# A graph, attention and mixture-of-experts block: how edge tiles are buffered, how tokens get their expert places, and in which order the tables are written

**Profiler page.** One profiled execution on the slowest core, in us unless ns is written; L12 is line 12 of the kernel. 1 busy time (PEld: TensorE's weight loads), 2 busy tenths in 40 slices (PEclk: granted clock), 3 DMA queues, 4 the chain that ended last, 5 costly groups with the idle time before them and its releaser, 6 DMA issues. The chain is left out here.

```text
span 2802.6 us, 36158 instructions
## 1 busy us (share of the span) xinstructions
PE 2582.9 (92%) x13712; PEld 1673.2 (60%) x13712; DVE 1115.7 (40%) x2349; ACT 576.3 (21%) x1082; POOL 447.5 (16%) x390
## 2 busy tenths in 40 slices
PE   5787998999999999998999998999999769999998
PEld 4566764555554444443655558756955358887786
DVE  7788206000046565653423237304732322322232
ACT  1111102211102333333221013202400112222222
POOL 0000000000004666667000000000000012222222
PEclk7888999999999999999999999999999879999999
DMA  2000202111000000101210202000000755225444
GB/s 80 1 1 12 57 1 61 42 58 33 12 0 1 1 1 1 34 1 29 56 34 29 79 22 58 18 0 9 20 1 23 265 196 185 96 90 179 176 178 152
DMA packets 55245, 160.44 MB, mean 57 GB/s; under 512 B 12822, under 2 KB 38929, under 8 KB 52081
## 3 DMA queue, kind: packets, MB, share of 16 engines
q1 hardware_dynamic: 44268, 90.96, 9.2%
q0 software_dynamic: 10864, 67.91, 8.3%
HBM read 124.97 MB, written 37.39 MB: 58 GB/s over the span
## 5 line engine op out<-in xcount | busy, mean ns | idle before, releaser
L603 PE MATMUL job_banks<-F,weights 128*128 128x417 f32 (+1 forms) x1056 | 380.5, 523 | 15.5 <-DMA weights<-in_m_w 5.8
L603 PEld LDWEIGHTS job_banks<-F,weights 128*128 128x128 f32 x1056 | 203.3, 193 | 190.6 <-issue 181.0
L1729 DVE TENSOR_REDUCE R<-job_banks 125x1 f32<-125x417 f32 x360 | 194.3, 586 | 146.2 <-PE job_banks L917 145.5
L787 PE MATMUL job_banks<-hstage 125*128 125x100 bf16 x2160 | 154.7, 234 | 58.2 <-DVE hstage L1593 52.9
L917 PE MATMUL job_banks<-R,F 64*125 64x417 f32 x720 | 168.1, 546 | 23.2 <-DVE R L1762 11.0
L787 PEld LDWEIGHTS job_banks<-hstage 125*128 125x128 bf16 x2160 | 125.9, 113 | 82.5 <-DVE hstage L1593 81.7
L603 PE MATMUL job_banks<-R,F 125*128 125x417 f32 (+1 forms) x444 | 158.6, 512 | 1.8 <-ACT F L1166 1.2
L951 PE MATMUL job_banks<-F,R 64*125 64x417 f32 x720 | 157.6, 514 | 1.8 <-DVE R L1729 1.8
L1130 PEld LDWEIGHTS job_banks<-kstage,R 128*128 128x128 f32 x1344 | 155.0, 195 | 5.0 <-DVE kstage L2024 1.5
L1130 PE MATMUL job_banks<-kstage,R 128*128 128x128 f32 x1344 | 155.2, 278 | 1.1 <-DVE kstage L2024 1.1
L1070 PE MATMUL job_banks<-weights,F 128*125 128x192 f32 x800 | 147.5, 332 | 6.0 <-DMA TC<-in_gat_w 4.8
(11 more groups left out here) (372 smaller groups left out, 3526.6 us busy)
## 6 DMA issues: line engine op xcount, KB each, us to landing
R<-in_down SPq DMA_DIRECT2D x4, 3072.0 KB, 11.0
R<-in_up SPq DMA_DIRECT2D x4, 3072.0 KB, 18.4
F<-in_down SPq DMA_DIRECT2D x4, 3072.0 KB, 11.7
F<-in_up SPq DMA_DIRECT2D x4, 3072.0 KB, 19.3
weights<-in_wqkv SPq DMA_DIRECT2D x12, 384.0 KB, 3.0
R<-in_gat_wt POOLq DMA_DIRECT2D x1, 4608.0 KB, 14.8
X<-in_x SPq DMA_DIRECT2D x1, 3750.0 KB
x_dram<-X POOLq DMA_DIRECT2D x1, 3750.0 KB, 20.2
```

Of the source, the lines that this page charges most:

```text
L603: mm = nc.tensor.matmul(jp[s][0:m, c, 0:n], lhs(s, k), rhs(k, at, n), start=(k == 0), stop=(k == kts - 1))
L787: mm = nc.tensor.matmul(sets[b % 2][:, k, 0:4 * PER], hot_src[s][:, k * TL:k * TL + P], hot_dst[s].rearrange("p q d -> p (q d)"), start=Fa ...
L1729: V.tensor_reduce(peaks[:, t, h, c:c + 1], banks[0:TL, bank + h, 0:CW], AX.X, ALU.max).then_inc(S["turn_used"], 1)
```

**Starting point.**

| | us |
|---|---|
| median of 3 runs | 2803.48 (2803.11 to 2805.05) |
| profiled execution, its time | 2804.4 |
| profiled execution, its span | 2802.6 |
| PE busy | 2582.9 (92%) |
| DVE busy | 1115.7 (40%) |
| ACT busy | 576.3 (21%) |
| POOL busy | 447.5 (16%) |

**Computes.**

```python
x = x + _L0_gnn_ref(_layernorm(x), edge_index, edge_weight, ...)  # Wd/Wu bottleneck, then two _gcn
x = x + _L0_ffn_ref(_layernorm(x)[None], ...)[0]                  # attention, MLP
x = x + _L1_gnn_ref(_layernorm(x), edge_index, ...)               # two GAT layers
x = x + _L1_ffn_ref(_layernorm(x)[None], ...)[0]                  # experts

def _gcn(x, W, b, row, col, ew):
    x = x @ W
    deg = jax.ops.segment_sum(ew, col, num_segments=n) + 1.0
    dinv = jax.lax.rsqrt(deg)
    agg = jax.ops.segment_sum((dinv[row] * ew * dinv[col])[:, None] * x[row], col, num_segments=n)
    return agg + (dinv * dinv)[:, None] * x + b

# _L1_ffn_ref
logits = _gelu(x @ w1 + b1) @ w2 + b2
routing = jax.nn.softmax(logits, axis=-1)
topv, topi = jax.lax.top_k(routing, 2)
sparse = jnp.sum(jax.nn.one_hot(topi, 8) * topv[..., None], axis=-2)
sparse = sparse / (jnp.sum(sparse, axis=-1, keepdims=True) + 1e-8)
z = _gelu(jnp.einsum('bsh,ehd->bsed', x, down_w) + down_b)
moe_out = jnp.einsum('bseh,bse->bsh', jnp.einsum('bsed,edh->bseh', z, up_w), sparse)
return _layer_norm(x + moe_out, gamma, beta)
```

**Change tried.** Four hot tiles are in flight in the bucket loop where there were two, and a turn makes four tiles; a bucket's range is therefore rounded up to a multiple of four tiles. ScalarE writes the ten normalized rows in the loop that VectorE wrote. The logits are summed straight into rows of tokens by 30 small matmuls, most of them placed among the matmuls of the last job ahead of them. The two experts are chosen from the logits and not from the softmax, and the places are found with one scan, one table, and an integer shift and mask. TensorE reads four of the nine slot bounds ahead of the matmul of the lists and five behind it. The stream table is written from the queue of SyncE where GpSimd's had it, and the base table and expert 1's weights are started behind the first gather; the gates go ahead of them. The first gather takes its list without a copy. In the loop over slots the table of the square root is loaded ahead of the wait for its input.

```diff
-PAD = ET + 1
+PAD = ET + 3
+TURN = 4
...
                 sp.wait_ge(S["stream_ready"], 1)
+                sp.dma_start(stream_dram.rearrange("(p t) d -> p t d", t=TT), t0).then_inc(S["stream_saved"], 16)
                 sp.dma_start(sum_dram.rearrange("(p t) d -> p t d", t=TT)[:, :, 0:D], t0).then_inc(S["sum_made"], 16)
+                E.skip("gates")
+                sp.wait_ge(S["route_ready"], 1)
+                sp.wait_ge(S["gates_ready"], 1)
+                sp.dma_start(sum_dram.rearrange("(p t) d -> p t d", t=TT)[:, :, D:D + 2], two_gates).then_inc(S["sum_made"], 16)
+                sp.wait_ge(S["x_gathered"], 16)
                 sp.wait_ge(S["base_ready"], 1)
                 sp.dma_start(base_dram.rearrange("(p t) d -> p t d", t=TT), xt).then_inc(S["base_made"], 16)
-                E.skip("gates")
                 for t in E.JD:
                     t.wait(sp)
                 expert_weights(1, [(w_down[1], A["down"][1]), (w_up[1], A["up"][1])])
...
+                    for s in range(TURN):
+                        pe.wait_ge(S[f"tile_hot{s}"], turn)
                         for k in range(TT):
                             mm = nc.tensor.matmul(sets[b % 2][:, k, 0:4 * PER], hot_src[s][:, k * TL:k * TL + P],
                                                   hot_dst[s].rearrange("p q d -> p (q d)"), start=False, stop=False,
                                                   skip_group_check=True)
-                        mm.then_inc(S[f"pair_used{s}"], 1)
+                        mm.then_inc(S[f"hot_used{s}"], 1)
...
-                jobs(3, KD, f0)
-                job(lambda s, k: wm2[:, k, :], 3, on(f1), m=8, weights=False)
-                E.wait_all_out()
-                unit([(lambda bank, t=t: bank[0:TL, t * 8:t * 8 + 8], ys[0][0:8, tok(t)]) for t in range(TT)])
+                jobs(2, KD, f0)
+                s = E.next_job()
+                b = E.next_unit()
+                E.W[s].add(16)
+                E.W[s].wait(pe)
+                E.JO[s].wait(pe)
+                E.TO[b].wait(pe)
+                logits = up[b][0:TL, 0:8 * TT].rearrange("p (t e) -> p t e", t=TT)
+                nc.tensor.matmul(logits, col("m_b2", rows=8).to_broadcast([8, TL]),
+                                 ident[0:8, 0:8].rearrange("p (o c) -> p o c", o=1).to_broadcast([8, TT, 8]), start=True, stop=False,
+                                 skip_group_check=True)
+
+                def add_logits(tiles, ks):
+                    for t in tiles:
+                        for k in ks:
+                            mm = nc.tensor.matmul(logits[:, t, :], f1[:, k, tok(t)], wm2[:, k, :], start=False, stop=(k == 2),
+                                                  skip_group_check=True)
+                    return mm
+
+                for c, (at, n) in enumerate(CH):
+                    for k in range(KD):
+                        mm = nc.tensor.matmul(jp[s][:, c, 0:n], slot_w(s, k), f0[:, k, bass.ds(at, n)], start=(k == 0),
+                                              stop=(k == KD - 1))
+                    E.JD[s].inc(mm)
+                    if c == 1:
+                        E.JO[1 - s].wait(pe)
+                        add_logits(range(TT), (0, 1))
+                        pe.wait_ge(S[f"job_out{s}"], E.JO[s].value() + 1)
+                        add_logits(range(3), (2,))
+                for c, tiles in ((2, (3, 4, 5)), (3, (6, 7, 8, 9))):
+                    pe.wait_ge(S[f"job_out{s}"], E.JO[s].value() + c)
+                    mm = add_logits(tiles, (2,))
+                E.JO[s].add(3)
+                E.TD[b].inc(mm)
+                E.TO[b].add(1)
...
-                ends = [pe.value_load(first_slot[0:1, e:e + 1], min_val=1 + (e > 0), max_val=SLOTS - (e == 0))
-                        for e in range(EXPERTS + 1)]
+
+                def bounds_from(e, n):
+                    return [pe.value_load(first_slot[0:1, i:i + 1], min_val=1 + (i > 0), max_val=SLOTS - (i == 0))
+                            for i in range(e, e + n)]
+
+                ends = bounds_from(0, 4)
                 pe.wait_ge(S["one_hot"], 1)
                 for i in range(CHOICES * TT):
                     mm = nc.tensor.matmul(up[0][:, 0:SLOTS + 2], hot_row[i // TT][:, i % TT, :], hot_slot[:, i, :],
                                           start=(i == 0), stop=(i == CHOICES * TT - 1))
                 mm.then_inc(S["one_hot"], 1)
+                ends += bounds_from(4, EXPERTS - 3)
...
+                if row_turned_after(b + 1) is not None:
+                    t = row_turned_after(b + 1)
+                    act.wait_ge(S["rows_scaled"], 1)
+                    if t >= 2:
+                        act.wait_ge(S["side_done"], turns_after(ROWS_AFTER[t - 2] + 1))
+                    move(row_stage[0][t % 2], xt[:, t, :], ACT.Identity, bias=rs2[0:TL, t:t + 1],
+                         scale=rs[0:TL, t:t + 1]).then_inc(S["row_normal"], 1)
...
-                take(lambda s, bank, at, n: move(ys[0][0:8, bass.ds(at, n)], bank[0:8, :], ACT.Identity, bias=col("m_b2", rows=8)))
                 E.skip_in_loop(units=1)
                 act.wait_ge(S["lg_ready"], 1)
-                nc.scalar.activation(lg[0:TL, :], lg[0:TL, :], ACT.Exp).then_inc(S["lg_exp"], 1)
+                nc.scalar.activation(pr[0:TL, :], pr[0:TL, :], ACT.Exp).then_inc(S["lg_exp"], 1)
...
+                            nc.scalar.activation(mneg[:, 0:1], ones[:, 0:1], ACT.Sqrt).then_inc(S["table_loaded"], 1)
+                            act.wait_ge(S["table_loaded"], s)
                             act.wait_ge(S["slot_var"], s)
                             act.sem_inc(Tally.passed[act.engine], 1)
                             nc.scalar.activation(z_root, z_var, ACT.Sqrt).then_inc(S["slot_root"], 1)
...
-            then(V.tensor_scalar(more, iota[0:BUCKETS, 0:2 * HALF:2], ends[:, 1:2], None, ALU.is_lt))
+            then(V.tensor_scalar(more, iota[0:BUCKETS, 0:ET:TURN], ends[:, 1:2], None, ALU.is_lt))
...
-                    for s in range(2):
-                        e = nc.s_assert_within(turn * 2 + shift + (s - 2 * BUCKETS * HALF), 0, ET, skip_runtime_bounds_check_because=
-                                               "a bucket's turns run over its range of tiles, within 0 to ET")
-                        dve.wait_ge(S[f"pair_used{s}"], turn)
+                    for s in range(TURN):
+                        e = nc.s_assert_within(turn * TURN + shift + (s - 2 * BUCKETS * HALF), 0, PAD - 1, skip_runtime_bounds_check_because=
+                                               "a bucket's turns run over its range of tiles, within 0 to PAD")
+                        dve.wait_ge(S[f"hot_used{s}"], turn)
...
-                if row_turned_after(b + 1) is not None:
-                    row_staged(row_turned_after(b + 1))
+                    V.scalar_tensor_tensor(rs2[0:TL, :], mvt[:, :, 0], -1.0, rs[0:TL, :], ALU.mult, ALU.mult).then_inc(
+                        S["rows_scaled"], 1)
...
                 then(V.tensor_reduce(top, lg3, AX.X, ALU.max))
-                V.tensor_tensor(lg3, lg3, wide(top), ALU.subtract).then_inc(S["lg_ready"], 1)
-                dve.wait_ge(S["lg_exp"], 1)
-                then(V.tensor_reduce(top, lg3, AX.X, ALU.add))
-                then(V.reciprocal(m10[0:TL, 10:20], top))
-                then(V.tensor_tensor(lg3, lg3, wide(m10[0:TL, 10:20]), ALU.mult))
-
-                then(V.tensor_copy(pr3, lg3))
-                hot = [lg3, t3]
-                gates = m10[0:TL, 0:CHOICES * TT]
+                V.tensor_tensor(pr3, lg3, wide(top), ALU.subtract).then_inc(S["lg_ready"], 1)
                 for c in range(CHOICES):
-                    top = gates[:, c * TT:(c + 1) * TT]
-                    then(V.tensor_reduce(top, pr3, AX.X, ALU.max))
-                    then(V.tensor_tensor(t3, pr3, wide(top), ALU.not_equal))
+                    if c == 1:
+                        then(V.scalar_tensor_tensor(lg3, hot[0], -BIG, lg3, ALU.mult, ALU.add))
+                        then(V.tensor_reduce(top, lg3, AX.X, ALU.max))
+                    then(V.tensor_tensor(t3, lg3, wide(top), ALU.not_equal))
                     then(V.scalar_tensor_tensor(t3, t3, 100.0, number, ALU.mult, ALU.add))
                     mine = m10[0:TL, 20 + c * TT:30 + c * TT]
                     then(V.tensor_reduce(mine, t3, AX.X, ALU.min))
                     then(V.tensor_tensor(hot[c], number, wide(mine), ALU.is_equal))
-                    if c == 0:
-                        then(V.scalar_tensor_tensor(pr3, hot[0], -4.0, pr3, ALU.mult, ALU.add))
                 V.tensor_tensor(oh3, hot[0], hot[1], ALU.add).then_inc(S["chosen"], 1)
...
-                V.tensor_copy(rank, up[1][0:TL, 0:80].rearrange("p (t e) -> p t e", t=TT))
-                then(V.tensor_copy(scratch, up[1][0:TL, 80:160].rearrange("p (t e) -> p t e", t=TT)))
-                then(V.memset(upto[:, 0, :], 0.0))
-                for t in range(1, TT):
```

(110 more changed lines are left out.)

22 lines of the change are left out of this document (7 added, 15 removed).

**Estimate beforehand.** VectorE was taken to bound the bucket loop, TensorE nearly as full, and expert 1's weights the second slot. From 2803.5 us: minus 12 (loop), plus 8 (second slot), minus 1 (square-root table), about 2798 us; range 2776 to 2811 us.

**Outcome.** Change in run time: -1.1%.

The changed kernel takes 2773.43 us (median of 4 runs, 2772.62 to 2774.34) where the kernel before took 2803.3 us beside it: ratio 0.9892, 95% interval 0.9875 to 0.9909, faster by 30 us. The span of the profiled execution is 2770.8 us. TensorE's busy time fell by 14 us, although it does 194 matmuls more.

What follows compares the result with a forecast made beforehand.

Steps and rivals of the forecast that it cites:

- The bucket loop: Loop of one-hot tiles: four buffers and ten rows moved to ScalarE, against 16 rounding tiles, gain 12 us net.
- The halving: Bucket loop: because TensorE is nearly as full as VectorE, only about half of the buffer gain was counted.
- The 11 us for the 16 tiles: Bucket loop: about 8 buckets needing three turns, rounded up to eight tiles, add 16 tiles, costing 11 us.
- TensorE's fullness: Bucket loop: TensorE was taken as nearly as full as VectorE, the fuller engine.
- The routing: Choice of experts: the 5.8 us weights wait goes, logits 3 us sooner, about 8 us more; first gather issued 17 us sooner.
- Expert 1's weights: Second slot: weights queue behind three tables (93 us plus 18 us), land near 2300 us; slot starts about 8 us later.
- The rows by ScalarE: Bucket loop: ten rows moved from VectorE to ScalarE take away another 6 us.
- the square-root table ahead of its wait: Very end of the kernel: loading the square-root table earlier saves about 1 us.
- a case of about 2770 us: Second slot: table writes overlap better, expert 1's weights are in time, it starts 20 us sooner; no chance of its own given.

**Why the direction was right and the size wrong.**

**The main cause.** The 30 us come from the bucket loop, where VectorE writes one-hot matrices for TensorE: with four of them in flight, and not two, neither engine waits long for the other. Put alone into the kernel before, the four buffers and the turns of four tiles (the loop's part alone, below) brought 37 us (2766.4 us for 2803.3 us); the whole change with the buffers cut to two, all else kept, took 2824.1 us for 2773.4 us. All the rest of the change is a net cost of 7 us.

**The bucket loop: right mechanism, a gain mis-sized by a factor of three.** The prediction counted 12 us net for the loop: most of the 29.3 us in which VectorE waits for TensorE, 6 us for the rows, minus 11 us for 16 tiles of rounding, and of that only half, because TensorE seemed nearly as full. The expert block, which comes behind the graph stages, began 41.3 us sooner. Two steps failed:
- The halving. VectorE's wait for TensorE fell from 29.3 to 2.0 us, nearly whole. Without the halving the prediction's own terms give 24 us.
- 22.3 us of idle time booked to "issue" were put at nothing without a reason. They fell to 6.6 us, which brings the sum to 40 us. With two buffers and half as many turns they were 28.4 us, so they are not the price of a turn; they went with the waits. Why isn't shown. In the program VectorE's reads of a bucket's bounds stand behind the buffer waits of the bucket before, so the waits may hold them up; no run tested this.

The 11 us for the 16 tiles came out smaller too: with the loop's part alone VectorE was idle for 9.5 us of the loop and not 49.1 us, and its busy time rose by only 2.6 us, from 215.9 to 218.5 us. Together that is the 37 us. With two buffers, turns of four tiles with their 16 more tiles took 8.6 us longer than turns of two; why they add so little busy time with four buffers isn't shown.

TensorE's fullness was misread. With the loop's part alone, VectorE was busy for 49.5 of the 50 us from 150 to 200 us, while TensorE was busy for 45.6 us at 0.90 of its clock: it could take the tiles as fast as VectorE made them. Before, it had shown 39.5 to 40.5 us of busy time in 50 us at a granted clock of 0.80 to 0.91, and with the gaps gone it ran at 1.00, where 160 more tile matmuls took 145.4 us and not 154.7 us. The page "TensorE: Matmul & The Clock Gate" of the Trainium skill (Part 1) says that the clock gate follows how busy TensorE has recently been. The trace agrees in that the dense loop has the full clock, but only roughly: the whole change with two buffers had 0.97 of it from 100 to 200 us at 38.5 to 38.7 us of busy time in 50 us. That run also shows that the clock isn't the gain: at 0.97, VectorE was busy for 42.5 us of each 50 us, as it was in the kernel before at 0.91 and 0.88 (42.8 and 42.3 us). And in stretches at the full clock in both kernels (20 tile matmuls in 1.30 us before, 40 in 2.7 us after) a bucket took 4.41 us before and 3.60 us after.

**The routing: right.** The prediction had the first gather issued 17 us sooner and said the gain would be given back. Counted from the expert block's first matmul it was issued 16.1 us sooner, and its rows came 21.8 us sooner, as it landed faster too; the wait of 5.8 us for the last weights of the logits job is gone.

**Expert 1's weights: right in kind and net size.** The prediction was that three tables of 3.84 MB in a row on one queue would bring these weights in late, so that the second slot starts 8 us later: 93 us for the tables, and 18 us behind them for the weights. Counted from the same first matmul the slot starts 8.4 us later, behind a wait of 30.9 us. The base table had landed by 2243.0 us and the second half of the weights 17 us behind it. The tables weren't written in one go, as the third waits for the first gather, which the forecast left out; even so the weights landed 130 us behind the block's first matmul, where the forecast comes to 128 us (near 2300 us, with that matmul at 2171.7 us). While the first two are written, the DMA engines are busy to about 0.33 and move 122 to 127 GB/s. The page "DMA: Bandwidth & Descriptors" of the Trainium skill (Why a DMA increments its semaphore by 16 and not by 1) says that a DMA uses the largest number of engines, up to 16, that divides the slowest dimensions of its access patterns; by that rule, 125 rows give an estimate of 5 engines of 16, or 0.31, and the trace agrees. With the base table alone written as 112 and 13 rows, the wait fell to 11.8 us and the time to 2757.3 us. With the old order of writes there was no wait for these weights and the time was 2764.4 us; there the last weights of the logits were waited for again (6.6 us), TensorE stood idle for 12.5 us and not 7.5 us ahead of the first gather, and a later gather cost 6.6 us. Another load may play a part: expert 2's weights were started at 2229.7 us, when half of expert 1's were still on their way, and the DMA engines were busy to 0.97 from 2230 to 2245 us. What that cost wasn't separated; in the kernel before, expert 2's weights were started only at 2293.7 us, and the second half of expert 1's took 53.7 us all the same.

**The small terms.** The rows by ScalarE were worth 4.7 us for 6 us forecast, the square-root table ahead of its wait 0.8 us for 1 us. A term of 1.9 us was missing: TensorE's first matmuls behind the long wait ran at half clock.

**The range.** The prediction was 2798 us, 2776 to 2811 us; the time lies 2.6 us below its low end. The prediction also named a case of about 2770 us, in which the tables overlap and the weights are there in time. That the time came near it is coincidence: TensorE waited 30.9 us for those weights. A loop gain of the full idle time wasn't among the cases.

**What to carry to other kernels.**

When two engines pass tiles through two buffers and both show idle time, take the whole idle time ahead of the pacing engine's instructions as what more buffers may bring, the "issue" part with it: here 43.1 of 51.8 us went. Don't halve it because the other engine looks nearly as full: here TensorE, busy for 79 to 81% of the time before, took every tile in time once there were four buffers. After shortening a stage, look at what the stage behind it waits for: here the routing got 21.8 us shorter, and the wait for weights behind it came to 30.9 us. A table of 125 rows written in one DMA kept a third of the DMA engines busy, and half of a load issued behind it came late; writing it as two DMAs of 112 and 13 rows took 16 us off the kernel for one changed line and one wait's count.

**What the runs showed that was not expected.**

- Idle time that the profile books to "issue" mostly went when buffers were added: 22.3 us before, 28.4 us with two buffers and half the turns, 6.6 us with four buffers.
- Making turns longer without more buffers is a loss: with two buffers, turns of four tiles took 2824.1 us and turns of two 2815.5 us.
- A load of 3 MB issued behind a table whose write keeps a third of the DMA engines busy landed 48.3 us after issue, its twin, started 0.4 us sooner, after 16.8 us. Why the twin wasn't held up isn't shown. With the base table spread over more engines the pair took 31.5 and 23.7 us.
